# The first group of a self attention, placed two ticks earlier in a tick schedule

### What does this kernel compute?

```python
x = x + _L0_xattn_ref(_layernorm(x), ctx_1024, mask, ...)  # 16 heads over 257 context rows
x = x + _L0_attn_ref(_layernorm(x), ...)                   # causal self attention, 16 heads
x = x + _L0_ffn_ref(_layernorm(x), ...)                    # channel mix
x = x + _L1_xattn_ref(...); x = x + _L1_attn_ref(...); x = x + _L1_ffn_ref(...)

def _L0_attn_ref(x, Wq, bq, Wk, bk, Wv, bv, Wo, bo):
    q, k, v = (split_heads(x @ W + b) for W, b in ((Wq, bq), (Wk, bk), (Wv, bv)))
    scores = jnp.einsum('bhqd,bhkd->bhqk', q, k) / math.sqrt(hd)
    scores = jnp.where(causal[None, None], scores, -10000.0)
    probs = jax.nn.softmax(scores, axis=-1)
    ctx = jnp.einsum('bhqk,bhkd->bhqd', probs, v).transpose(0, 2, 1, 3).reshape(b, s, d)
    return ctx @ Wo + bo
```

### What was edited?

One number in the table of starts.

```diff
 START = {
-    "sa": (23, 31, 39, 47),
+    "sa": (21, 31, 39, 47),
     "cm": (68, 76, 84, 92),
```

### Where does the old version spend its time?

One profiled execution on the slowest core, in us unless ns is written; L12 is line 12 of the kernel. 1 busy time (PEld: TensorE's weight loads), 2 busy tenths in 40 slices (PEclk: granted clock), 3 DMA queues, 4 the chain that ended last, 5 costly groups with the idle time before them and its releaser, 6 DMA issues.

```text
span 177.3 us, 4849 instructions; the slowest of 8 cores (174.8 to 177.3 us)
## 1 busy us (share of the span) xinstructions
PE 145.7 (82%) x1608; PEld 111.7 (63%) x1608; DVE 139.2 (79%) x544; ACT 110.8 (62%) x345; POOL 67.0 (38%) x104
## 2 busy tenths in 40 slices
PE   0569899999999988577669879899777698889993
PEld 0337677776777756455538556568656487769992
DVE  1375876997898885688796999999999957579894
ACT  0343788889889988266763455556577684585540
POOL 0327290456570210633452222148993445410000
PEclk9999999999999999999996999999999969999999
DMA  4799999998100000000000000000000000000011
GB/s 101 205 299 211 228 321 343 237 221 260 43 0 6 0 0 4 2 4 2 0 4 0 6 0 0 2 4 4 0 0 4 0 4 2 2 0 4 0 30 31
DMA packets 5368, 11.43 MB, mean 64 GB/s; under 512 B 608, under 2 KB 3552, under 8 KB 5216
## 3 DMA queue, kind: packets, MB, share of 16 engines
q1 hardware_dynamic: 4336, 10.34, 21.2%
q10 hardware_dynamic: 1008, 0.79, 1.9%
HBM read 10.86 MB, written 0.26 MB: 63 GB/s over the span
## 4 chain that ended last, share of the span: by engine, by line
PE 51%; DVE 27%; issue 8%; ACT 6%; POOL 3%; DMA 2%; DVEq 0%; ACTq 0%; POOLq 0%
PE all_banks L405 9%; PE all_banks L517 6%; PE all_banks L419 5%; PE all_banks L502 5%; PE all_banks L1836 5%; DVE attention_k_blocks L789 4%; PE all_banks L1850 4%; PE all_banks L484 3%; PE all_banks L1580 2%; DVE attention_shifted L1057 2%; DMA all_keys_t<-in_ctx_t_dram 2%; PE all_banks L1569 2%; ACT attention_v_blocks L977 2%; ACT gelu_hidden L1598 1%; DVE attention_maxima L1052 1%
## 5 line engine op out<-in xcount | busy, mean ns | idle before, releaser
L547 ACT ACTIVATE xa_probs<-xa_masked,xa_neg_max 128x257 f32<-128x257 f32 x64 | 31.8, 502 | 3.3 <-DVE xa_neg_max L564 3.3
L564 DVE CUSTOM_DVE_ANT_0 xa_masked<-all_banks,xa_mask 128x257 f32<-128x257 f32 x64 | 24.4, 420 | 7.9 <-PE all_banks L517 7.7
L536 ACT ACTIVATE xa_probs_t<-all_banks 128x512 f32<-128x512 f32 x32 | 18.9, 591 | 9.9 <-PE all_banks L405 9.3
L405 PE MATMUL all_banks<-all_constants,xa_probs 128*128 128x128 f32 x128 | 21.1, 289 | 1.1 <-ACT xa_probs_t L536 1.0
L405 PEld LDWEIGHTS all_banks<-all_constants,xa_probs 128*128 128x128 f32 x128 | 14.7, 147 | 5.2 <-issue 4.4
L419 PE MATMUL all_banks<-all_keys_t,all_matrices 128*128 128x257 f32 x32 | 12.0, 462 | 5.6 <-DMA all_keys_t<-in_ctx_t_dram 5.6
L789 POOL TENSOR_TENSOR attention_k_blocks<-attention_k_t,all_constants 128x256 f32<-128x256 f32 x16 | 11.1, 715 | 11.1 <-ACT attention_k_t L961 11.1
L517 PE MATMUL all_banks<-xa_k_t,xa_q_blocks 32*128 32x257 f32 x128 | 12.5, 462 | 2.3 <-DVE xa_neg_max L564 1.4
L381 POOL TENSOR_TENSOR xa_own_inv<-xa_inv_den,all_constants 128x512 f32<-128x512 f32 x4 | 4.2, 1049 | 25.6 <-DVE xa_inv_den L702 25.6
L1836 PE MATMUL all_banks<-late_x_t,all_matrices 128*128 128x256 f32 x40 | 11.9, 388 | 0.5 <-ACT moe_gate L1865 0.5
L547 ACT ACTIVATION_READ_ACCUMULATOR xa_probs<-xa_masked,xa_neg_max 128x1 f32 x64 | 12.3, 193 | 0.0
(11 more groups left out here) (242 smaller groups left out, 390.5 us busy)
## 6 DMA issues: line engine op xcount, KB each, us to landing
all_matrices<-in_matrices_dram SPq DMA_DIRECT2D x1, 2756.5 KB, 20.4
all_keys<-in_ctx_rows_dram SPq DMA_DIRECT2D x4, 512.0 KB, 18.0
all_keys_t<-in_ctx_t_dram SPq DMA_DIRECT2D x3, 514.0 KB, 11.8
xa_mask<-in_mask_dram SPq DMA_DIRECT2D x3, 514.0 KB, 17.3
all_keys_t<-in_ctx_t_dram ACTq DMA_DIRECT2D x4, 128.5 KB, 7.4
all_rows<-in_rows_dram SPq DMA_DIRECT2D x1, 384.5 KB, 14.3
xa_mask<-in_mask_dram SPq DMA_DIRECT2D x2, 128.5 KB, 6.9
xa_mask<-in_mask_dram SPq DMA_DIRECT2D x1, 257.0 KB, 9.5
```

Source lines behind the costliest of these rows:

```text
L405: mm = nc.tensor.transpose(turned[:, at:at + P], probs[s % 2][:, 2 * part + i, c * P:(c + 1) * P], const["identity"])
L536: nc.scalar.activation(probs_t[s % 2][:, 2 * part:2 * part + 2, :, :].rearrange("p i c k -> p (i c k)"), turned, ACT.Copy).then_inc(p_copi ...
L547: last = nc.scalar.activation(probs[s % 2][:, i, :], masked[s % 2][:, i, :], ACT.Exp, bias=neg_max[:, s, i:i + 1], scale=-1.0, accum_out=d ...
L564: nc.vector.tensor_tensor_reduce(masked[s % 2][:, i, :], scores[i][:, 0:KEYS], mask_add[:, s * KEYS:(s + 1) * KEYS], 1.0, BIG, ALU.add, AL ...
```

### How long did it take before?

| | before |
|---|---|
| time, median of 3 runs | 179.72 us (179.26 to 180.23) |
| the profiled execution: its time, and span of its slowest core | 179.05 us, 177.3 us |
| spans of the eight cores | 174.8 to 177.3 us |
| PE / DVE / ACT / POOL busy, share of the span | 82 / 79 / 62 / 38% |
| 70 to 75 us (5 us): PE / DVE / ACT / POOL busy | 2.94 / 3.12 / 1.22 / 3.13 us |
| 75 to 80 us | 3.71 / 4.53 / 2.74 / 1.86 us |
| 85 to 90 us | 3.72 / 4.01 / 2.92 / 2.54 us |
| 90 to 95 us, mean granted clock 0.84 | 3.62 / 4.25 / 3.48 / 1.68 us |

### What did the forecast say?

No engine is full where the change acts; the hand-over between engines in fixed program order was taken as the bound. Terms of +0.3 - 0.3 + 0.9 gave +0.9 us, so 180.6 us, range 179.0 to 181.8.

### Did it help?

The edit cost 1.4% of the run time.

The changed kernel took 182.0 us (median of 4, 180.77 to 182.21) against 179.74 us before (median of 4): a ratio of 1.014, 95% interval 1.0085 to 1.0197. It is slower, and by more than the 0.9 us forecast. In two later sets of runs, on two different chips, the ratio was 1.0121 (1.0085 to 1.0157) and 1.0117 (1.0031 to 1.0203).

The account below looks back on a forecast made before the run.

Parts of the forecast that it names:

- the wait: On ACT, COPY_Z of group 0 waits for PE's TURN_Z, delaying value blocks and group 3's key copy; 0.9 us more on DVE.
- Collapse of the last cross-attention group: End of cross attention, DVE: group 0's key blocks go before group 3's collapse, half hidden; 0.3 us charged to its output.
- Credit for the earlier value product: On PE, group 0's 1.06 us value product leaves the place before the scores, which come earlier; 0.3 us credited.
- one of waits gained and lost: Whole kernel: no work added or removed, so only waits count; +0.3 - 0.3 + 0.9 = +0.9 us.
- The other side: Self attention: earlier scores carry through, gaining 1.06 us, and COPY_Z finds input ready; 178.7 us; faster by over 0.5%: 0.17.

### Why the prediction had the wait right and the time too low

**The main cause: one ACT instruction in front of work that others wait for.** The copy of group 0's turned z (the transposed output of its heads; COPY_Z, L1010) moved on ACT from behind the value blocks of group 2 to before them, where its input was not there. ACT idled 0.85 us for PE; the key copy of group 3, which stands behind, came 3.23 us behind the exponentials of group 1 instead of 2.26, and DVE waited 1.89 us for it instead of 0.92. With that copy put back alone, the changed kernel went from 1.2% to 0.3% over before (1.0033, 0.9995 to 1.0072) and the 2.26 us came back; with only that copy and its transpose early in the kernel before, the ratio was 1.0111 (1.0070 to 1.0153). The prediction named this wait and its path, and gave it 0.9 us; it measured 0.97 us. The Trainium skill, page "PSUM — Partial Sum Buffer", section "Engine vs sequencer instructions", calls ScalarE's queue a strict FIFO; the trace agrees, with value blocks whose input was ready standing 0.85 us behind a copy whose input was not.

**Collapse of the last cross-attention group.** The prediction let DVE build the key blocks of group 0 before it collapses cross-attention group 3 (gathers its heads) and charged 0.3 us, on the assumption that half of the 0.75 us of key blocks would hide in the idle time of DVE. They hid less: beside a POOL operation they took 1.61 us, and the group's output came 0.64 us later. The profile before had the warning, since two such blocks of group 3 took 1.18 us there, beside POOL's own, and 0.75 us only where POOL was idle. The Trainium skill, page "GPSIMD Engine Reference", section "1. Specifications", says that the SBUF interfaces of GpSimd are shared with VectorE and contended by instructions with two SBUF inputs. The trace agrees: the key blocks are such instructions, and the POOL operation beside them went from 1.05 to 1.24 us.

**Credit for the earlier value product.** The prediction took the value product out of the way of group 0's scores and credited 0.3 us, which cancelled the point above. Both were too small and still cancelled. With only the stages from the copy of x to the value product moved, the output of cross-attention group 3 came 0.64 us later, the update of x by group 0 came 0.22 us earlier, and the time did not change (0.9987, 0.9950 to 1.0024). That 0.22 us is not kept when the scores and what follows them move as well: with the whole group early and only the copy of z put back, the scores started 0.12 us earlier still, yet the update came 0.29 us later (29.50 against 29.21 us). Which instruction takes it is not shown, as these stages were not moved alone.

**The step that failed is the sum, "one of waits gained and lost".** It forecast 0.9 us, and on cores at clock 1.00 the order of instructions did cost 1.06 us. The measured loss was 2.1 to 2.3 us. The sum held no term for TensorE's granted clock and gave no reason for leaving it out, though the profile before showed 0.84 in one stretch of the self attention on its slowest core, and 1.00 throughout the same stretch on others. In one set of runs the mean granted clock was 0.972 for the changed kernel against 0.987 before, 0.983 with the one copy put back, 0.978 with only that copy and its transpose early. One low stretch between 90 and 103 us cost a core 1.3 us. So the median came 0.2 us above the top of the range, 181.8 us. With ten matmuls put into PE's gaps and the wait left in, no core of the profiled execution fell below clock 1.00 between 88 and 103 us, and the ratio was 1.0045 against 1.0117 without them in the same set (the intervals, 1.0013 to 1.0076 and 1.0031 to 1.0203, overlap).

The Trainium skill, page "TensorE: Matmul & The Clock Gate", section "Part 1: The HAM clock gate", says that the throttled clock is the default and that activity releases it, with two levels, 1.2 and 2.4 GHz. The trace agrees on the levels: every low mean is a part of the stretch at half clock, 1.2 GHz. On the activity it agrees in part. On core 7, with PE busy 5.43 of 8.5 us the mean clock after it was 0.87, with 7.57 of 8.5 us it was 1.00; but another core of the unfilled kernel, with 5.39 us, stayed at 1.00.

**What stays open.** That moving the one copy takes away the 1 us of order and part of the rest (1.6 us of 2.2 in all), and that moving it and its transpose brings nearly the whole loss, is shown. That the rest is the granted clock is supported, not settled. For it: in all four series of executions with the wait on ACT and no filling (three of the changed kernel, one with only the copy and its transpose early) the mean clock was 0.972 to 0.978, and in the four without the wait (two of the kernel before, one with the copy put back, one with the head early) 0.983 to 0.988. An estimate from the spans of single cores also comes out near the loss: in the kernel before, cores with a mean clock of 0.971 took 176.9 us and those with 1.00 took 174.4, so the fall by 0.015 is worth about 1.2 us, and with the 1.06 us of order that makes 2.3 us, where the mean core lost 2.08. Against it: with the gaps filled, 7 of 8 cores ran low earlier, between 70 and 88 us, and the mean clock rose only from 0.978 to 0.981 while the time fell by 1.35 us, more than the same estimate gives for 0.003; and the time is that of the slowest of eight cores, which differ. Why the clock falls on one core and not on another of the same kernel is not shown.

**The other side, group 0 running ahead so that its copy finds its input ready,** did not come about. The turned z stood on PE behind the transposes of group 1's probabilities, and those waited for ACT itself; however early group 0 is, that copy waits for its neighbour group.

### What carries over to other kernels?

When one group of a software pipeline is shifted, write the new neighbours of each of its instructions on every engine and ask of each whose output it now stands behind. An instruction with slack of its own can delay a neighbour that has none: the product that the copy of z feeds ended at 86.86 us on core 7 and was used at 90.25, while the value blocks behind that copy had no slack. Move head and tail separately, since here the head was neutral and one tail instruction cost nearly all. And where the profile shows cores of one kernel at different granted clocks in the same stretch, let the range carry a further half-clock stretch (here 1.3 us), because an added wait empties PE as well and may bring one.

### What did the runs show of the hardware?

- The same two key blocks on DVE took 0.75 us where POOL was idle, and 1.61 us beside a POOL multiplication with 128x512 outputs, which itself went from 1.05 to 1.24 us. An operation that moves to "idle" time of DVE may double.
- Work nobody reads may make a kernel faster: with ten matmuls of 128x128 added, 10 executions took 179.03 to 180.73 us, and 4 without them 180.03 to 182.24 on the same chip. The ranges, and the intervals of the two ratios, overlap.
- The instruction order costs the same on every core to within 0.03 us as long as the clock is 1.00 (output of group 3 at 15.33 to 15.35 on 7 of 8 cores), so single cores compare to hundredths where the time of the kernel compares to tenths of a per cent.
